# Symmetric soft-attention scores: their column blocks dealt round the four row tiles, six blocks mirrored

## The chip, the cores and the metric

The kernel runs on one core of a Trainium2 chip. The metric is the device time of one execution in microseconds (us). The core has five engines that run their own instruction streams and meet at semaphores: TensorE (PE, matrix products and transposes, results in eight PSUM banks), VectorE (DVE), ScalarE (ACT), GpSimd (POOL) and SyncE (SP, which starts the transfers).

## The reference

Sixteen graphs of 512 nodes and 384 features go through two blocks of two attention layers each. The first block's layers (0 and 1, called soft here) are the ones that change (in short form):

```python
u = jnp.einsum('bid,bjd->bij', h, h) / temper
a = jax.nn.softmax(u, axis=-1)
delta = a * adjacency_matrix
attn = delta / (jnp.sum(delta, axis=-1, keepdims=True) + 1e-10)
hl, hs, hr = h @ wl.T + b_l, h @ ws.T + b_s, h @ wr.T + b_r
ctx = (attn * upper) @ hl + diag(attn) * hs + (attn * lower) @ hr
h = relu((ctx - mean) / sqrt(var + 1e-12) * g + beta)
```

The score matrix u is h times its own transpose, hence symmetric: block (i, j) is the transpose of block (j, i). The second block's layers (2 and 3) weigh left and right products of their own; each block adds its result to x.

## The kernel before

**Pairs and sections.** Graphs go in eight pairs, b = 0 and 1. Seven pairs run in a hardware loop, the eighth is written out behind it (`turns`). Each engine walks the same list of sections (`sections`, line 42), each named by a letter, b and the layer l, and does its own part of each in that order. In a soft layer T transposes h, E makes the scores u, F makes softmax and the values, H the products hs, D transposes the attention, K the context and its statistics, L normalises it, and R (layers 1 and 3) applies gain and bias and adds to x. E is drawn ahead so that TensorE has work while other engines end the other graph's layer. Around the soft scores the order is E(1,0), L(0,0), F(1,0); then E(0,1), L(1,0), F(0,1); then E(1,1), L(0,1), R(0,1), F(1,1); and at the loop's end E(0,0) of the next pair, L(1,3), R(1,3), the jump, F(0,0). Every engine keeps this order: what stands behind a waiting instruction on its engine waits too.

**Scores.** A score job U is one row tile t of 128 rows in one bank. All products are split in a high and a low part, three matrix products for each of three feature chunks, nine per job (`split_product`, L419). Tile t computes the columns from its diagonal block to the right, at least 256: 512, 384, 256 and 256 columns. The blocks below the diagonal are mirrored: ScalarE copies blocks above the diagonal of tiles 0 and 1 into the tiles `upper` and `lower` (L622, L625), and TensorE transposes five of them back into the banks (`complete_scores`, L438) right behind V0, the first value product of F. So block (3, 2) alone is computed twice.

**Softmax.** VectorE takes each row tile's maximum (`row_max`, rmax L724, then nmax L726), ScalarE the exponential (L588), which also sets the bank free. Row tile 0 is complete without mirroring, and its maximum is taken in E; the others follow in F, behind which VectorE adds the bias to the eight value products V0 to V7 (L691), masks with the adjacency (L777) and takes the diagonal apart. V4 to V7 take the banks of U0 to U3, so they wait for the exponentials. In H VectorE makes `hs` (L822) of four more products, whose banks D's transposes (L520) take again.

**Sections L and R.** L is four ScalarE operations (L673) that wait for VectorE's offset (L882). In R VectorE multiplies by the gain (L888), POOL adds (L993), VectorE adds to x (L893).

Of the kernel before, what the change touches and what calls it, by code (L numbers as in the profile page):

```python
# [29 lines left out]
ACT = mybir.ActivationFunctionType  # L30
# [4 lines left out]
P = 128  # L35
# [3 lines left out]
MIN_COLS = 256  # L39
# [49 lines left out]
def program(nc, x, adj, adj_t, wl, bl, ws, bs, wr, br, ln_w, ln_b, w_left, w_right, w_lin, b_lin, ln_a, ln_b2, norm_t, out):  # L89
# [9 lines left out]
    def keys(section, layers, n, loop=LOOP):  # L99
        return [(b, l, i) for s, b, l in loop if s == section and l in layers for i in range(n)]  # L100
# [39 lines left out]

    ROW_KEYS = [(b, l, t) for s, b, l in LOOP if l in SOFT and s in "EF" for t in ([0] if s == "E" else range(1, NT))]
    V_KEYS = [(b, l, i) for k, b, l, i in jobs if k == "V"]

    with ExitStack() as ctx:
# [3 lines left out]
        def signal(name, k, step=1, ahead=0):  # L148
            return Signal(ctx, nc, name, k, step, ahead)
# [54 lines left out]

        full = {k: signal("full_" + k, ROW_KEYS if k == "U" else [(b, l, i) for kk, b, l, i in jobs if kk == k], 1,
                          {"T": NC, "U": 1}.get(k, 0))
                for k in ("T", "U", "M", "V", "HS", "D", "C", "UL", "UR")}
        row1_done = signal("row1_done", keys("E", SOFT, 1), 1, 1)

# [5 lines left out]
        htlo_done = signal("hTlo_done", keys("T", BOTH, NC), 1, NC)  # L215
        max_done = signal("max_done", ROW_KEYS, 1, 1)
        nmax_done = signal("nmax_done", ROW_KEYS, 1, 1)
        above_done = signal("above_done", keys("E", SOFT, 2), 1, 2)
        exp_done = signal("exp_done", keys("F", BOTH, NT))
# [174 lines left out]
        def _(pe):  # L394
# [43 lines left out]
            def complete_scores(b, l, it):  # L438


                pe.wait_ge(above_done.sem, above_done.at(e_turn(it, b, l), (b, l, 1)))
                for t in range(1, NT):
                    dst = bank[bank_of[("U", b, l, t)]]

                    for j in range(min(t, NT - 2)):
                        ins = pe.transpose(dst[:, j * P:(j + 1) * P], (upper, lower)[j][:, t - 1 - j, :], ident[:, :])
                    ins.then_inc(full["U"].sem, 1)

            def run(s, b, l, it, last):
                soft = l in SOFT  # L450
                for job in jobs_of(s, b, l):
# [11 lines left out]
                    if kind == "U":  # L463
                        if i == 0:
                            wait_h(b, l, it)
                        cols = slice(i * P, (i + 1) * P)
                        to = slice(min(i * P, S - MIN_COLS), S)
                        dst = open_bank(job, it, last)
                        ins = split_product(dst[:, to], [(hthi[b][:, c, cols], htlo[b][:, c, cols], hthi[b][:, c, to], htlo[b][:, c, to])
                                                         for c in range(NC)])  # L470
                        if i == 0:
                            ins.then_inc(full["U"].sem, 1)
                        if i == 1:
                            ins.then_inc(row1_done.sem, 1)
                    if kind == "M":
# [78 lines left out]
            pe.wait_ge(const_done, 3)  # L554
            turns(pe, run, [*full.values(), row1_done])

# [5 lines left out]
        def _(act):  # L562
# [23 lines left out]
            def softmax_exp(b, l, t, it):  # L586
                act.wait_ge(nmax_done.sem, nmax_done.at(e_turn(it, b, l) if t == 0 else it, (b, l, t)))
                act.activation(e[:, t, :], source_of("U", b, l, t)[:, :], ACT.Exp, bias=vecs["nmax"][:, b, l, t:t + 1],  # L588
                               scale=SCALE, accum_out=vecs["esum"][:, b, l, t:t + 1]).then_inc(exp_done.sem, 1)
# [5 lines left out]
            def run(s, b, l, it, last):  # L595
# [20 lines left out]
                if s == "E" and soft:  # L616


                    act.wait_ge(alo_done.sem, alo_done.at(it if (b, l) == (0, 0) else it - 1, (1, 3, NT - 1)))

                    act.wait_ge(full["U"].sem, full["U"].at(it, (b, l, 0)))
                    act.activation(upper[:, 0:NT - 1, :], source_of("U", b, l, 0)[:, P:S].rearrange("p (j q) -> p j q", q=P),  # L622
                                   ACT.Copy).then_inc(above_done.sem, 1)
                    act.wait_ge(row1_done.sem, row1_done.at(it, (b, l, 0)))
                    act.activation(lower[:, 0:NT - 2, :], source_of("U", b, l, 1)[:, 2 * P:S].rearrange("p (j q) -> p j q", q=P),  # L625
                                   ACT.Copy).then_inc(above_done.sem, 1)
                if s == "F" and soft:
# [53 lines left out]
        def _(dve):  # L681
# [62 lines left out]
            def run(s, b, l, it, last):  # L744
# [9 lines left out]
                if s == "T":  # L754
                    for c in range(NC):
                        dve.wait_ge(relu_done.sem, relu_done.at(it, (b, l, c)))
                        dve.tensor_copy(hthi[b][:, c, :], htf[:, relu_done.index[(b, l, c)] % HRING, :]).then_inc(hthi_done.sem, 1)  # L757
                if s == "E" and soft:

                    dve.wait_ge(above_done.sem, above_done.at(it, (b, l, 0)))  # L760
                    row_max(b, l, 0, it)
                if s == "E" and not soft:
# [4 lines left out]
                if s == "F" and soft:  # L767
                    if l == 0:
                        dve.wait_ge(adj_in[b].sem, adj_in[b].at(it - 1, "a"))
                    for t in range(1, NT):  # L770
                        row_max(b, l, t, it)
# [272 lines left out]
```

## Time and profile before

| what | value |
|---|---|
| median of 3 runs (lowest to highest) | 2728.29 us (2728.08 to 2732.36) |
| span of the profiled execution | 2731.4 us |
| PE busy | 2595.0 us (95%), 14816 products and transposes |
| DVE, POOL, ACT busy | 1950.0 (71%), 1505.6 (55%), 1179.4 (43%) |
| granted TensorE clock, mean | 0.988 of full speed |

The span is from the first to the last instruction; the page gives no other time of that execution. Busy time of PE counts products that overlap in its pipeline, so 95% does not mean that TensorE is never late; the time of a product is better read from the starts of two neighbours. The chain that ended last is followed back from the end, at each step to what released the step, so it names the engine that sets the time at each moment. A wait is put down to the releaser that came last; "issue" means that the trace shows none.

### The profile page before, as it was taken

The page shows a single profiled execution, that of the slowest core. Times are in us where ns is not written, and L with a number is a line of the kernel's source. Part 1 is how long each engine was busy: PE and PEld are TensorE (multiplying, and loading weights), DVE is VectorE, ACT ScalarE, POOL GpSimd, SP SyncE. Part 2 cuts the span into 40 slices and gives each one's busy share as a digit, 9 for nine tenths or more (in the row PEclk, how much of TensorE's full clock was granted, in tenths as well). Part 3 has the DMA queues.
Part 4 walks back from the last instruction along what each step waited for, and adds up shares of the span by engine and source line. Part 5 has one row for each costly group of instructions (what it writes and reads, how often), then busy time and mean ns, then how long its engine had stood idle before and what let it go on. Part 6 is the DMA issues. An engine that isn't in the chain of part 4 may idle for free.

```text
span 2731.4 us, 44232 instructions
## 1 busy us (share of the span) xinstructions
PE 2595.0 (95%) x14816; PEld 2432.2 (89%) x14816; DVE 1950.0 (71%) x4484; ACT 1179.4 (43%) x2116; POOL 1505.6 (55%) x1485
## 2 busy tenths in 40 slices
PE   7999989999899998999989999899998999999997
PEld 7989889899798998989989899898998989999896
DVE  5785767857678577785677856778577785787756
ACT  3434444344444444344434444344443344443443
POOL 4565455654556544565545655556554565545645
PEclk9999999999999999999999999999999999999999
DMA  4110221101211012110121101211012110120111
GB/s 152 36 32 17 71 97 36 36 22 63 96 36 36 30 63 88 36 36 30 63 88 36 36 30 64 88 36 35 30 64 88 36 35 30 63 94 28 35 30 32
DMA packets 88585, 140.03 MB, mean 51 GB/s; under 512 B 4848, under 2 KB 71920, under 8 KB 88304
## 3 DMA queue, kind: packets, MB, share of 16 engines
q1 hardware_dynamic: 88304, 136.60, 15.4%
q8 instruction: 138, 2.26, 0.3%
q14 instruction: 143, 1.17, 0.1%
HBM read 124.00 MB, written 12.58 MB: 50 GB/s over the span
## 4 chain that ended last, share of the span: by engine, by line
PE 69%; DVE 17%; issue 6%; ACT 4%; POOL 3%; DVEq 0%; ACTq 0%; POOLq 0%
PE bank L419 65%; DVE n L888 2%; DVE x L893 2%; PE bank L461 2%; DVE e L777 2%; DVE biased L691 1%; DVE vlo L765 1%; PE bank L520 1%; ACT n L673 1%; DVE stats L710 1%; DVE rmax L724 1%; DVE n L893 1%; ACT whi L566 1%; POOL linlo L918 1%; DVE stats L859 1%
## 5 line engine op out<-in xcount | busy, mean ns | idle before, releaser
L419 PE MATMUL bank<-whi,hThi 128*128 128x384 f32 x1536 | 528.1, 344 | 40.2 <-ACT e L588 27.4
L419 PE MATMUL bank<-whi,hTlo 128*128 128x384 f32 x1536 | 522.8, 340 | 0.0
L419 PE MATMUL bank<-wlo,hThi 128*128 128x384 f32 x1536 | 522.8, 340 | 0.0
L918 POOL TENSOR_TENSOR vlo<-biased,vhi 128x384 fp32r<-128x384 f32 x256 | 263.7, 1030 | 290.4 <-ACT vhi L571 290.4
L937 POOL TENSOR_TENSOR hTlo<-hTf,hThi 128x512 fp32r<-128x512 f32 x192 | 251.7, 1320 | 208.5 <-DVE hThi L757 208.5
L419 PEld LDWEIGHTS bank<-whi,hThi 128*128 128x128 f32 x1536 | 294.0, 191 | 47.8 <-ACT e L588 32.1
L419 PEld LDWEIGHTS bank<-wlo,hThi 128*128 128x128 f32 x1536 | 294.4, 192 | 1.5
L419 PEld LDWEIGHTS bank<-whi,hTlo 128*128 128x128 f32 x1536 | 293.8, 191 | 0.0
L419 PE MATMUL bank<-hThi,vhi 128*128 128x256 f32 (+2 forms) x768 | 252.8, 329 | 27.7 <-issue 19.3
L974 POOL TENSOR_TENSOR e<-e,lower 128x128 f32<-128x128 f32 x128 | 93.5, 730 | 318.0 <-DVE e L805 318.0
L913 POOL TENSOR_TENSOR wlo<-wraw,whi 128x1152 fp32r<-128x1152 f32 x99 | 261.9, 2675 | 7.2 <-ACT whi L566 7.2
L419 PE MATMUL bank<-hTlo,vhi 128*128 128x256 f32 (+2 forms) x768 | 250.9, 327 | 0.0
L419 PE MATMUL bank<-hThi,vlo 128*128 128x256 f32 (+2 forms) x768 | 250.2, 326 | 0.0
L673 ACT ACTIVATE n<-n,off,rs 128x384 f32<-128x384 f32 x256 | 160.3, 697 | 182.7 <-DVE off L882 182.7
L571 ACT ACTIVATE vhi<-biased 128x384 fp32r<-128x384 f32 x256 | 134.0, 524 | 242.9 <-DVE biased L691 242.9
L419 PE MATMUL bank<-vhi,attThi 128*128 128x384 f32 x640 | 220.7, 345 | 13.0 <-DVE attTlo L840 10.3
L757 DVE CAST hThi<-hTf 128x512 fp32r<-128x512 f32 x192 | 125.5, 674 | 146.1 <-ACT hTf L611 80.0
L419 PE MATMUL bank<-hThi,whi 128*128 128x512 f32 x576 | 228.0, 396 | 0.3 <-issue 0.2
L419 PE MATMUL bank<-hThi,wlo 128*128 128x512 f32 x576 | 227.5, 395 | 0.0
L419 PE MATMUL bank<-hTlo,whi 128*128 128x512 f32 x576 | 227.4, 395 | 0.0
L859 DVE BATCH_NORM_STATS2 stats<-n 128x6 f32<-128x384 f32 x256 | 143.5, 561 | 115.2 <-ACT n L668 110.8
L691 DVE TENSOR_TENSOR biased<-bank,bias 128x384 f32<-128x384 f32 x384 | 210.7, 549 | 9.9 <-PE bank L419 5.4
(111 smaller groups left out, 6610.5 us busy)
## 6 DMA issues: line engine op xcount, KB each, us to landing
adj<-in_adj_dram SPq DMA_DIRECT2D x16, 1024.0 KB, 8.0
adjT<-in_adj_t_dram SPq DMA_DIRECT2D x16, 1024.0 KB, 10.2
x<-in_x_dram SPq DMA_DIRECT2D x32, 384.0 KB, 4.5
out_dram<-n SPq DMA_DIRECT2D x32, 384.0 KB, 3.2
wraw<-in_L_gnn_Wl_dram SPq DMA_DIRECT2D x17, 576.0 KB, 3.9
wraw<-in_L_gnn_Wr_dram SPq DMA_DIRECT2D x17, 576.0 KB, 4.1
wraw<-in_L_gnn_Ws_dram SPq DMA_DIRECT2D x17, 576.0 KB, 4.5
wraw<-in_L_gnn_W_left_dram SPq DMA_DIRECT2D x16, 576.0 KB, 4.9
```

The source lines that it names most:

```text
L419: ins = pe.matmul(dst, a, c, start=(k == 0), stop=(k == total - 1))
L461: ins = pe.transpose(dst[:, t * P:(t + 1) * P], n[:, t, i * P:(i + 1) * P], ident[:, :])
L571: act.activation(dst, biased[:, biased_done.index[(b, l, i)] % RING, :], ACT.Copy).then_inc(vhi_done.sem, 1)
L673: act.activation(n[:, t, :], n[:, t, :], ACT.Identity, bias=vecs["off"][:, b, l, t:t + 1], scale=vecs["rs"][:, b, l, t:t + 1]).then_inc(no ...
L691: dve.tensor_tensor(biased[:, biased_done.index[(b, l, i)] % RING, :], source_of("V", b, l, i)[:, 0:D], bias[:, slot, :], ALU.add).then_in ...
L757: dve.tensor_copy(hthi[b][:, c, :], htf[:, relu_done.index[(b, l, c)] % HRING, :]).then_inc(hthi_done.sem, 1)
L859: dve.bn_stats(stats[:, t, :], n[:, t, :]).then_inc(stats_done.sem, 1)
L893: dve.scalar_tensor_tensor(out=dst[:, t, :], in0=n[:, t, :], scalar=0.0, in1=xs[b][:, t, :], op0=ALU.max, op1=ALU.add).then_inc(resid_done ...
L913: pool.tensor_tensor(wlo[:, s], wraw[:, s], whi[:, s].bitcast(F32), ALU.subtract).then_inc(wlo_done[s].sem, 1)
L918: pool.tensor_tensor(dst, biased[:, biased_done.index[(b, l, i)] % RING, :], hi.bitcast(F32), ALU.subtract).then_inc(vlo_done.sem, 1)
L937: pool.tensor_tensor(htlo[b][:, c, :], htf[:, relu_done.index[(b, l, c)] % HRING, :], hthi[b][:, c, :].bitcast(F32), ALU.subtract).then_in ...
L974: pool.tensor_tensor(blk, blk, lower[:, t, :], ALU.add).then_inc(scores_done.sem, 1)
```

## The change

Row tiles now compute the column blocks 0 to 2, 1 to 3, 2 and 3, and 0 and 3 (384, 384, 256 and 256 columns), each pair of blocks once. The products of tile 3 read and write two blocks that lie apart. Six blocks are mirrored: each tile lacks one or two, tile 0 too. ScalarE copies from all four tiles, two blocks of tiles 0 and 1, one of tiles 2 and 3, each when its own tile is done. Row tile 0's maximum moves from E to F. The core of the diff:

```diff
-    ROW_KEYS = [(b, l, t) for s, b, l in LOOP if l in SOFT and s in "EF" for t in ([0] if s == "E" else range(1, NT))]
+    ROW_KEYS = keys("F", SOFT, NT)
+
+
+    OWN = [(0, 1, 2), (1, 2, 3), (2, 3), (0, 3)]
+    MIRRORED = [(0, 1), (0, 2), (1, 2), (1, 3), (2, 3), (3, 0)]
...
-        row1_done = signal("row1_done", keys("E", SOFT, 1), 1, 1)
+        own_done = signal("own_done", keys("E", SOFT, NT), 1, NT)
...
-        above_done = signal("above_done", keys("E", SOFT, 2), 1, 2)
+        above_done = signal("above_done", keys("E", SOFT, NT), 1, NT)
...
-                pe.wait_ge(above_done.sem, above_done.at(e_turn(it, b, l), (b, l, 1)))
-                for t in range(1, NT):
+                pe.wait_ge(above_done.sem, above_done.at(e_turn(it, b, l), (b, l, NT - 1)))
+                for t in range(NT):
                     dst = bank[bank_of[("U", b, l, t)]]
-
-                    for j in range(min(t, NT - 2)):
-                        ins = pe.transpose(dst[:, j * P:(j + 1) * P], (upper, lower)[j][:, t - 1 - j, :], ident[:, :])
+                    for k, (i, j) in enumerate(MIRRORED):
+                        if j == t:
+                            ins = pe.transpose(dst[:, i * P:(i + 1) * P], (upper, lower)[k // NT][:, k % NT, :], ident[:, :])
                     ins.then_inc(full["U"].sem, 1)
...
-                        to = slice(min(i * P, S - MIN_COLS), S)
+                        step = OWN[i][1] - OWN[i][0]
+
+                        def own(a):
+                            return a.rearrange("p (t q) -> p t q", q=P)[:, OWN[i][0]:OWN[i][-1] + 1:step, :]
+
                         dst = open_bank(job, it, last)
-                        ins = split_product(dst[:, to], [(hthi[b][:, c, cols], htlo[b][:, c, cols], hthi[b][:, c, to], htlo[b][:, c, to])
-                                                         for c in range(NC)])
-                        if i == 0:
-                            ins.then_inc(full["U"].sem, 1)
-                        if i == 1:
-                            ins.then_inc(row1_done.sem, 1)
+                        split_product(own(dst[:, :]), [(hthi[b][:, c, cols], htlo[b][:, c, cols], own(hthi[b][:, c, :]), own(htlo[b][:, c, :]))
+                                                       for c in range(NC)]).then_inc(own_done.sem, 1)
...
-                    act.wait_ge(full["U"].sem, full["U"].at(it, (b, l, 0)))
-                    act.activation(upper[:, 0:NT - 1, :], source_of("U", b, l, 0)[:, P:S].rearrange("p (j q) -> p j q", q=P),
-                                   ACT.Copy).then_inc(above_done.sem, 1)
-                    act.wait_ge(row1_done.sem, row1_done.at(it, (b, l, 0)))
-                    act.activation(lower[:, 0:NT - 2, :], source_of("U", b, l, 1)[:, 2 * P:S].rearrange("p (j q) -> p j q", q=P),
-                                   ACT.Copy).then_inc(above_done.sem, 1)
+                    for t in range(NT):
+                        held = [k for k, (i, j) in enumerate(MIRRORED) if i == t]
+                        first = MIRRORED[held[0]][1]
+                        place = (upper, lower)[held[0] // NT][:, held[0] % NT:held[-1] % NT + 1, :]
+                        act.wait_ge(own_done.sem, own_done.at(it, (b, l, t)))
+                        act.activation(place, source_of("U", b, l, t)[:, first * P:(first + len(held)) * P].rearrange("p (j q) -> p j q", q=P),
+                                       ACT.Copy).then_inc(above_done.sem, 1)
...
-                if s == "E" and soft:
-
-                    dve.wait_ge(above_done.sem, above_done.at(it, (b, l, 0)))
-                    row_max(b, l, 0, it)
...
-                    for t in range(1, NT):
+                    for t in range(NT):
                         row_max(b, l, t, it)
```

The order of ScalarE's instructions from E(1,1) to F(1,1) (`bank4` to `bank7` hold U0 to U3, L673 and L678 are section L), before:

```order
L622 ACTIVATE upper<-bank4 128x384
L624 REGISTER_ALU
L625 ACTIVATE lower<-bank5 128x256
L671 REGISTER_ALU
L673 ACTIVATE n<-n,off,rs 128x384 x4
L588 ACTIVATE e,esum<-bank4,nmax 128x512
```

and now:

```order
L630 ACTIVATE upper<-bank4 128x256
L630 ACTIVATE upper<-bank5 128x256
L630 ACTIVATE lower<-bank6 128x128
L630 ACTIVATE lower<-bank7 128x128
L676 REGISTER_ALU
L678 ACTIVATE n<-n,off,rs 128x384 x4
```

Four copies instead of two stand ahead of L's four operations, the last of them from the bank of row tile 3.

VectorE's order at the same place (`off` is the offset that L waits for, the two lines with x4 are section R), before:

```order
L882 SCALAR_TENSOR_TENSOR off<-mv,rs 128x4
L760 REGISTER_ALU
L724 TENSOR_REDUCE rmax<-bank4 128x1
L726 TENSOR_SCALAR nmax<-rmax 128x1
L885 REGISTER_ALU
L888 TENSOR_TENSOR n<-n,gb 128x384 x4
L893 SCALAR_TENSOR_TENSOR x0<-n,x0 128x384 x4
L723 REGISTER_ALU
L724 TENSOR_REDUCE rmax<-bank5 128x1
L726 TENSOR_SCALAR nmax<-rmax 128x1
```

and now:

```order
L883 SCALAR_TENSOR_TENSOR off<-mv,rs 128x4
L886 REGISTER_ALU
L889 TENSOR_TENSOR n<-n,gb 128x384 x4
L894 SCALAR_TENSOR_TENSOR x0<-n,x0 128x384 x4
L728 REGISTER_ALU
L729 TENSOR_REDUCE rmax<-bank4 128x1
L731 TENSOR_SCALAR nmax<-rmax 128x1
L728 REGISTER_ALU
L729 TENSOR_REDUCE rmax<-bank5 128x1
L731 TENSOR_SCALAR nmax<-rmax 128x1
```

The maximum of row tile 0 (`bank4`) has moved from ahead of R to behind it.

VectorE's order at the loop's end, across the jump (COMPARE_AND_BRANCH; behind it stands F(0,0) of the last pair, which is written out), before:

```order
L882 SCALAR_TENSOR_TENSOR off<-mv,rs 128x4
L724 TENSOR_REDUCE rmax<-bank4 128x1
L726 TENSOR_SCALAR nmax<-rmax 128x1
L888 TENSOR_TENSOR n<-n,gb 128x384 x4
L893 SCALAR_TENSOR_TENSOR n<-n,x1 128x384 x4
L295 REGISTER_ALU
L295 COMPARE_AND_BRANCH
L724 TENSOR_REDUCE rmax<-bank5 128x1
L726 TENSOR_SCALAR nmax<-rmax 128x1
L724 TENSOR_REDUCE rmax<-bank6 128x1
```

and now:

```order
L883 SCALAR_TENSOR_TENSOR off<-mv,rs 128x4
L889 TENSOR_TENSOR n<-n,gb 128x384 x4
L894 SCALAR_TENSOR_TENSOR n<-n,x1 128x384 x4
L299 REGISTER_ALU
L299 COMPARE_AND_BRANCH
L729 TENSOR_REDUCE rmax<-bank4 128x1
L731 TENSOR_SCALAR nmax<-rmax 128x1
L729 TENSOR_REDUCE rmax<-bank5 128x1
L731 TENSOR_SCALAR nmax<-rmax 128x1
L729 TENSOR_REDUCE rmax<-bank6 128x1
```

Here it has moved from ahead of the jump to behind it.

## Rows read from the trace of the kernel before

**Rows 1.** The page's chain that ended last, by engine.

```profile
PE 69%; DVE 17%; issue 6%; ACT 4%; POOL 3%; DVEq 0%; ACTq 0%; POOLq 0%
```

**Rows 2.** Chain in order of time, 391 to 484.5: start, us, what.

```profile
409.83 0.55 PE bank L446 x5
...
470.05 14.11 PE bank L419 x78
...
484.18 0.04 ACT lower L625
...
484.46 0.55 ACT n L673
```

**Rows 3.** The same chain, 460 to 520.

```profile
486.39 2.54 DVE n L888 x2
...
508.77 0.48 DVE hs L822
```

**Rows 4.** Timeline of PE, 508 to 513: start, us, instruction, [idle before <-releaser].

```profile
509.30 0.66 PE L520 MATMUL bank<-ident,lower 128*128 128x128 f32 x4 [0.82 <-DVE hs L822]
```

**Rows 5.** Timeline of PE, 480 to 488.6, first product of each job.

```profile
480.32 0.39 PE L419 MATMUL bank<-hThi 128*128 128x512 f32 x1
...
482.40 0.33 PE L419 MATMUL bank<-hThi 128*128 128x384 f32 x1
...
483.98 0.28 PE L419 MATMUL bank<-hThi 128*128 128x256 f32 x1
...
485.05 0.28 PE L419 MATMUL bank<-hThi 128*128 128x256 f32 x1
...
486.13 0.34 PE L419 MATMUL bank<-whi,hThi 128*128 128x384 f32 x1
```

**Rows 6.** Timeline of ACT, 482.4 to 487.

```profile
482.60 0.49 ACT L622 ACTIVATE upper<-bank 128x384 f32<-128x384 f32 x1 [9.13 <-PE bank L419]
484.18 0.39 ACT L625 ACTIVATE lower<-bank 128x256 f32<-128x256 f32 x1 [1.09 <-PE bank L419]
484.46 2.50 ACT L673 ACTIVATE n<-n,off,rs 128x384 f32<-128x384 f32 x4
```

**Rows 7.** Timeline of DVE, 482 to 487.5.

```profile
483.92 0.16 DVE L882 SCALAR_TENSOR_TENSOR off<-mv,rs 128x4 f32<-128x4 f32 x1
...
485.26 2.38 DVE L888 TENSOR_TENSOR n<-n,gb 128x384 f32<-128x384 f32 x3 [0.30 <-ACT n L673]
```

**Rows 8.** Timeline of DVE, 490 to 493.3.

```profile
492.37 0.68 DVE L724 TENSOR_REDUCE rmax<-bank 128x1 f32<-128x512 f32 x1
...
493.18 0.69 DVE L724 TENSOR_REDUCE rmax<-bank 128x1 f32<-128x512 f32 x1
```

**Rows 9.** Timeline of DVE, 424.2 to 428.7, the end of F(1,0) and H(1,0).

```profile
426.02 0.56 DVE L822 TENSOR_TENSOR hs<-bank,bias 128x384 f32<-128x384 f32 x1 [0.33 <-PE bank L419]
427.58 0.56 DVE L822 TENSOR_TENSOR hs<-bank,bias 128x384 f32<-128x384 f32 x1 [1.00 <-PE bank L419]
```

**Rows 10.** Timeline of DVE, 366 to 374, behind the loop's jump.

```profile
368.99 0.69 DVE L724 TENSOR_REDUCE rmax<-bank 128x1 f32<-128x512 f32 x1 [2.15 <-issue]
...
372.79 0.15 DVE L726 TENSOR_SCALAR nmax<-rmax 128x1 f32<-128x1 f32 x1 [2.28 <-issue]
```

**Rows 11.** Timeline of PE, 367 to 371.8, V5 of F(0,0).

```profile
370.73 0.69 PE L419 MATMUL bank<-whi,hThi 128*128 128x384 f32 x1 [2.90 <-ACT e L588]
```

**Rows 12.** Timeline of PE, 492.5 to 493.5, V4 of F(1,1).

```profile
492.92 0.34 PE L419 MATMUL bank<-whi,hThi 128*128 128x384 f32 x1
```

**Rows 13.** Chain in order of time, 350 to 700.

```profile
366.84 1.93 issue
```

**Rows 14.** Waits of all engines: who waited for whom, us in total, times, longest.

```profile
DVE nmax L726 <- issue: 16.7, 6, 3.4
```

**Rows 15.** Stretches of PE: us, busy (count), granted clock, DMA share, GB/s.

```profile
371.00:376.00 5.00, 5.00 (x16) 0.50 1.02 336
```

**Rows 16.** Timeline of PE, 536 to 542, before the scores of F(0,2).

```profile
539.54 0.36 PE L419 MATMUL bank<-hThi,vhi 128*128 128x256 f32 x1 [1.84 <-issue]
```

More of the change, by code:

```diff
@@ L205, in program @@
         full = {k: signal("full_" + k, ROW_KEYS if k == "U" else [(b, l, i) for kk, b, l, i in jobs if kk == k], 1,
-                          {"T": NC, "U": 1}.get(k, 0))
+                          {"T": NC}.get(k, 0))
                 for k in ("T", "U", "M", "V", "HS", "D", "C", "UL", "UR")}
-        row1_done = signal("row1_done", keys("E", SOFT, 1), 1, 1)
+        own_done = signal("own_done", keys("E", SOFT, NT), 1, NT)
         masks_done = ctx.enter_context(nc.semaphore("masks_done"))
@@ L215, in program @@
         htlo_done = signal("hTlo_done", keys("T", BOTH, NC), 1, NC)
-        max_done = signal("max_done", ROW_KEYS, 1, 1)
-        nmax_done = signal("nmax_done", ROW_KEYS, 1, 1)
-        above_done = signal("above_done", keys("E", SOFT, 2), 1, 2)
+        max_done = signal("max_done", ROW_KEYS)
+        nmax_done = signal("nmax_done", ROW_KEYS)
+        above_done = signal("above_done", keys("E", SOFT, NT), 1, NT)
         exp_done = signal("exp_done", keys("F", BOTH, NT))
@@ L554, in _ @@
             pe.wait_ge(const_done, 3)
-            turns(pe, run, [*full.values(), row1_done])
+            turns(pe, run, [*full.values(), own_done])
         def source_of(kind, b, l, i):
@@ L586, in softmax_exp @@
             def softmax_exp(b, l, t, it):
-                act.wait_ge(nmax_done.sem, nmax_done.at(e_turn(it, b, l) if t == 0 else it, (b, l, t)))
+                act.wait_ge(nmax_done.sem, nmax_done.at(it, (b, l, t)))
                 act.activation(e[:, t, :], source_of("U", b, l, t)[:, :], ACT.Exp, bias=vecs["nmax"][:, b, l, t:t + 1],
```

## Prediction

> **What bounds the kernel now.** I read the page's chain first: TensorE (PE) holds 69% of it, VectorE (DVE) 17% [rows 1]. So a saving on TensorE counts only where the chain runs over TensorE, and the question is over which engine it runs at each place where soft scores are made. I call these a (E(1,0), then F(1,0)), b (E(0,1), F(0,1)), c (E(1,1), then L(0,1), R(0,1), F(1,1)) and d (E(0,0) at the loop's end, behind it L(1,3), R(1,3) and the jump, then F(0,0) of the next pair). a, b and c occur 8 times each, d 7 times, of which 6 go through the jump; F(0,0) of the first pair has its scores ahead of the loop.
>
> Next I read the chain piece by piece over one pair. Through a and b it is products all the way, 78 in one piece up to 484.16, with the five mirror transposes as a piece of 0.55 us [rows 2]. At c it leaves TensorE in the middle of the scores: at 484.18 it is ScalarE's copy `lower` (L625), then ScalarE's normalising of section L (L673) [rows 2], VectorE's gains of section R, everything VectorE does in F, down to `hs`, and only then TensorE again [rows 3], at transposes that had waited 0.82 us for `hs` [rows 4]. The reader is to see that a short copy is on the chain there because something long is queued behind it.
>
> **The change part by part.** *Fewer columns.* Row tile 0 is started at 480.32, tile 1 at 482.40, tile 2 at 483.98, tile 3 at 485.05, and V0 at 486.13 [rows 5]: nine products of 512 columns take 2.08 us, of 384 1.58, of 256 1.07 to 1.08. Tile 0 falls from 512 to 384: -0.50 us. Tiles 1 to 3 keep their widths. *One more transpose:* 0.55 / 5 [rows 2] = +0.11. Where TensorE is the chain this is -0.39 us.
>
> *Four copies for two, released by four tiles.* Copies of 384 and 256 columns last 0.49 and 0.39 us [rows 6], 0.105 per 128 columns, so one of 128 columns is worked out as 0.28. A copy starts 0.20 us behind the end of its products (482.40 to 482.60, 483.98 to 484.18, [rows 5, 6]). Before, ScalarE was through with them after tile 1. Now its last copy waits for tile 3, and section L is queued behind it. At c: tile 3 ends at 486.13 - 0.50 = 485.63, the last copy runs from 485.83 to 486.11, and L, which started 0.11 before the end of the copy ahead of it [rows 6], starts at 486.00, not 484.46: +1.54 us. The offset that L also needs was there at 484.08, and the first gain waited for L (0.30 us of idle time, released by L673) [rows 7], so nothing else sets its start. Who waits: VectorE's gains, POOL's additions, the residuals, and behind them in VectorE's own order every row maximum, exponential and bias of F(1,1).
>
> *Row maximum 0 moved.* It was taken in E, in c between the offset at 483.92 and the gain at 485.26, in idle time [rows 7]; now it stands in F as the first of four. From one row maximum to the next is 492.37 to 493.18, 0.81 us [rows 8].
>
> Now the places. **a and b:** VectorE enters F 0.81 us of work heavier, TensorE 0.11, so VectorE falls 0.70 us back against TensorE. Cover: it waits 0.33 and 1.00 us for the last two `hs` products [rows 9], 1.33 in all; 0.63 is left. L's lateness costs nothing here, as no section R follows and the layer's output is wanted only at the next T. If that cover were gone, the loss would be what is left of 0.81. So -0.39 each, 16 times, and once more for the first pair: 17 x -0.39 = -6.6 us.
>
> **c:** the chain moves by 1.54 + 0.81 = +2.35 us, 8 times: +18.8. TensorE's own saving is inside the 1.54. It gets a wait that it did not have: V4 takes the bank of U0, which exponential 0 empties. Row maximum 0 now starts at 492.37 + 1.54 = 493.91, and a product that waits for an exponential starts 1.74 us behind the start of its row maximum (368.99 to 370.73 at d [rows 10, 11]), so at 495.65; V4's place was 492.92 [rows 12], now 492.53. TensorE had reached the `hs` transposes at 509.30 - 0.82 = 508.48 [rows 4], 15.56 behind V4; now that is 511.21, and `hs` is there for 509.30 + 2.35 = 511.65. So this wait of 3.1 us adds nothing, with 0.44 us to spare.
>
> **d:** the chain goes through VectorE's jump [rows 13], and L there waits for the offset, long after the scores, so late copies cost nothing. Only row maximum 0 is added behind the jump: 0 to +0.81. The upper end holds in the last pair, which has no jump. In the other six, VectorE stands still twice: 2.15 us before the first row maximum and 2.28 before a later small operation [rows 10], each with no releaser ("issue"), and the second 16.7 us in 6 times [rows 14]. If that second stop ends at a time fixed by the jump, the extra maximum hides in it (0); if its length starts when VectorE gets there, it costs 0.81. I take the middle, 0.41: 0.81 + 6 x 0.41 = +3.3.
> The Trainium skill, "Runtime: NRT & Kernel Launch", Instruction fetch mechanics, says that a taken branch outside the pages held forces a fetch, and that the sequencer fetches the next page while it runs the current one. The trace agrees that the stops stand behind the jump; by that rule d would cost nothing in the six, and the sum would be 2.5 us lower.
>
> *Products over two separate blocks.* Tile 3 now reads and writes columns 0 to 127 and 384 to 511. No row shows a product in two pieces. Below: nothing saved, the columns are 256 as before. Above: two pieces as separate 128-column operations, 0.11 each [rows 2], 0.22 for 0.12 per product (1.08 / 9 [rows 5]): +0.10 x 9 = +0.9 us a section. I take 0, by the nearest row, the 256-column product.
>
> **Sum:** -6.6 + 18.8 + 3.3 = +15.5 us. The profiled execution spans 2731.4 us, 3.1 above the median of the runs (2728.29), so 2746.9 against its own time, 2743.8 against the median.
>
> **Rivals.** *Two pieces are dear.* +0.9 us at a and b on the chain (17 x 0.9) and at c, where the last copy comes later by as much (8 x 0.9): +22 more, 2766 us. For it: no row excludes it. Against: pieces of 128 columns are long. The Trainium skill, "SBUF — State Buffer", Door 1: The DMA port swizzle, says that non-contiguous access patterns in PSUM slow matmuls significantly; no run here shows it, and by that rule this rival would be the case.
>
> *The clock falls at c.* At d a wait of 2.90 us [rows 11] is followed by a stretch with a granted clock of 0.50, 1.2 GHz, in which 16 products take 5.00 us [rows 15], 0.31 each where full speed gives 0.18 (1.58 / 9 [rows 5]). The new 3.1 us wait at c may do the same. Sixteen such products cost 16 x 0.13 = 2.1 us more, against 0.44 us to spare, and TensorE's way to the `hs` transposes holds shorter waits that would shrink: 0 to 1.7 us each. At 1.3 it is +10, 2754 us. The Trainium skill, "TensorE: Matmul & The Clock Gate", Part 1, says an idle TensorE falls to half clock and gets full clock back only after sustained work; the trace agrees at d, and by that rule this rival's condition is met at c.
>
> *The next wait absorbs it.* Behind c, TensorE stops 1.84 us before the scores of F(0,2) [rows 16]. If that stop stayed where it is, c would cost 2.35 - 1.84 = 0.5, and the sum would be -6.6 + 4 + 3.3 = +0.7: no change, 2729 us. Against: what it waits for is made by VectorE and ScalarE behind R(1,1), which moves with the chain.
>
> *TensorE decides everywhere* (faster). If gains and row maxima at c and d had slack after all, every section would give its 0.39: 32 x -0.39 = -12.5, 2716 us. For it: PE at 69% of the chain. Against: the chain runs through L, R and F there [rows 2, 3]. It decides once c costs nothing and d nothing but its last pair.
>
> **How the numbers follow.** Forecast 0.68, dear pieces 0.07, clock 0.12, absorbed 0.08, TensorE everywhere 0.05. What a measurement of this kernel can tell from no change is 0.2%, 5.5 us. Slower: 0.68 + 0.07 + 0.12 = 0.87; same 0.08; faster 0.05. The forecast's own range is 2739 to 2749 (d from nothing to its whole price, the last copy 0.2 us either way at c); with the clock above and part of the absorption below, 2734 to 2757.
>
> **What the changed profile would show.** Nine products of tile 0 in 1.58 us and of tile 3 in 1.08 with six transposes at 0.11; at c the first normalising of L behind a fourth copy, about 4.1 us behind the start of tile 1 where it was 2.06; a new TensorE wait of about 3 us for ACT e at V4 of c; at a and b no wait of TensorE before the `hs` transposes; at d the wait at V4 instead of V5. I am wrong if L at c starts no later, if products of tile 3 take over 0.15 us each, or if TensorE waits for VectorE at a and b.

## The result, and the profile after

The changed kernel takes 2746.68 us (median of 4 runs, 2745.07 to 2747.99), the kernel before beside it 2728.51 us: a ratio of 1.0059, 95% interval [1.0046, 1.0071]. By the medians the change makes the kernel slower by 18.2 us, by the ratio on record by 16.1; the forecast was 2743.8 us, 15.5 slower. One execution of the kernel before, of 11190 us beside experiments 5 to 7, is left out of the ratios. The profiled execution spans 2744.4 us where that of before spanned 2731.4.

The page first, with the columns of the page before: busy time of the engines, the chain that ended last by engine, and the costliest group of products with the idle time ahead of it.

```profile
PE 2590.8 (94%) x14848; PEld 2444.4 (89%) x14848; DVE 1949.3 (71%) x4484; ACT 1194.5 (44%) x2180; POOL 1505.8 (55%) x1485
...
PE 69%; DVE 17%; issue 6%; ACT 4%; POOL 3%; DVEq 0%; ACTq 0%; DMA 0%; POOLq 0%; SPq 0%
...
L423 PE MATMUL bank<-whi,hThi 128*128 128x384 f32 x1536 | 533.8, 348 | 69.0 <-ACT e L592 54.6
```

The chain's shares are those of [rows 1]; the shares cannot show a change of 0.6%. TensorE is busy 4 us less, which says nothing yet, as three profiles of the kernel before lie between 2588.1 and 2595.1 us. But the kernel is longer, so TensorE waits more, and the last row names where: for ScalarE's exponential, 54.6 us. The same row of the page before has half of that:

```profile
L419 PE MATMUL bank<-whi,hThi 128*128 128x384 f32 x1536 | 528.1, 344 | 40.2 <-ACT e L588 27.4
```

The chain in order of time over the same pair as [rows 2, 3] (start, us, what):

```profile
394.37 17.73 PE bank L423 x105
412.09 0.65 PE bank L450 x6
...
471.98 15.71 PE bank L423 x96
...
488.49 1.30 ACT n L678 x2
489.81 2.54 DVE n L889 x2
492.36 2.25 DVE x L894 x2
...
495.88 0.61 DVE rmax L729
496.61 0.70 DVE rmax L729
497.43 0.70 DVE rmax L729
498.26 0.70 DVE rmax L729
```

At a and b the chain still runs over TensorE, with six mirror transposes in 0.65 us where five took 0.55. At c it now runs through all four row tiles of scores before it leaves TensorE at 487.7 for section L, and VectorE's part of it holds four row maxima where it held three. The timelines there (start, us, instruction, idle time before it and its releaser): TensorE's, the first products of tiles 0, 1 and 3 and of V0; then ScalarE's and VectorE's.

```profile
482.24 0.33 PE L423 MATMUL bank<-hThi 128*128 128x384 f32 x1
...
483.80 0.33 PE L423 MATMUL bank<-hThi 128*128 128x384 f32 x1
...
486.43 0.28 PE L423 MATMUL bank<-hThi 128*128 128x256 f32 x1
...
487.51 0.34 PE L423 MATMUL bank<-whi,hThi 128*128 128x384 f32 x1
```

```profile
486.63 0.28 ACT L630 ACTIVATE lower<-bank 128x128 f32<-128x128 f32 x1 [0.68 <-PE bank L423]
487.71 0.28 ACT L630 ACTIVATE lower<-bank 128x128 f32<-128x128 f32 x1 [0.80 <-PE bank L423]
487.88 2.50 ACT L678 ACTIVATE n<-n,off,rs 128x384 f32<-128x384 f32 x4
```

```profile
485.85 0.16 DVE L883 SCALAR_TENSOR_TENSOR off<-mv,rs 128x4 f32<-128x4 f32 x1
488.69 3.67 DVE L889 TENSOR_TENSOR n<-n,gb 128x384 f32<-128x384 f32 x4 [2.67 <-ACT n L678]
...
495.80 0.68 DVE L729 TENSOR_REDUCE rmax<-bank 128x1 f32<-128x512 f32 x1
```

Tile 0 takes 1.56 us where it took 2.08 [rows 5], the four tiles 5.27 where they took 5.81. L starts 5.64 us behind the first product, 4.08 behind that of tile 1, where it was 4.14 and 2.06 [rows 5, 6]; its offset had been ready for 1.9 us, and the first gain waits 2.67 us for L where it waited 0.30 [rows 7]. The first row maximum in F starts 7.92 us behind L, as before (492.37 - 484.46 = 7.91, [rows 6, 8]): nothing between them takes any of the lateness up.

### The profile page after: what moved, and what is told of

It is laid out like the page before. It is cut to its first block, busy times and chain, and to the rows that moved or that the text cites. A ratio compares the mean times of both kernels' runs of the same rounds, so it can differ in the third digit from the quotient of the medians.

```text
span 2744.4 us, 44293 instructions
## 1 busy us (share of the span) xinstructions
PE 2590.8 (94%) x14848; PEld 2444.4 (89%) x14848; DVE 1949.3 (71%) x4484; ACT 1194.5 (44%) x2180; POOL 1505.8 (55%) x1485
## 4 chain that ended last, share of the span: by engine, by line
PE 69%; DVE 17%; issue 6%; ACT 4%; POOL 3%; DVEq 0%; ACTq 0%; DMA 0%; POOLq 0%; SPq 0%
PE bank L423 66%; DVE n L889 2%; DVE x L894 2%; PE bank L465 2%; DVE e L778 2%; DVE vlo L766 1%; DVE biased L696 1%; ACT n L678 1%; PE bank L524 1%; DVE rmax L729 1%; DVE stats L715 1%; DVE n L894 1%; ACT whi L570 1%; POOL linlo L919 1%; DVE stats L860 1%
## 5 line engine op out<-in xcount | busy, mean ns | idle before, releaser
L423 PE MATMUL bank<-whi,hThi 128*128 128x384 f32 x1536 | 533.8, 348 | 69.0 <-ACT e L592 54.6
L678 ACT ACTIVATE n<-n,off,rs 128x384 f32<-128x384 f32 x256 | 160.2, 697 | 167.8 <-DVE off L883 167.8
L696 DVE TENSOR_TENSOR biased<-bank,bias 128x384 f32<-128x384 f32 x384 | 210.7, 549 | 14.9 <-PE bank L423 11.6
## 6 DMA issues: line engine op xcount, KB each, us to landing
adjT<-in_adj_t_dram SPq DMA_DIRECT2D x16, 1024.0 KB, 10.1
```

The lines of the kernel that those rows point to most:

```text
L423: ins = pe.matmul(dst, a, c, start=(k == 0), stop=(k == total - 1))
L678: act.activation(n[:, t, :], n[:, t, :], ACT.Identity, bias=vecs["off"][:, b, l, t:t + 1], scale=vecs["rs"][:, b, l, t:t + 1]).then_inc(no ...
L696: dve.tensor_tensor(biased[:, biased_done.index[(b, l, i)] % RING, :], source_of("V", b, l, i)[:, 0:D], bias[:, slot, :], ALU.add).then_in ...
```

## How the trace was read by places

For each of the 32 soft sections I took the time from the first score product to the first product of section K, the end of the softmax's way (28.50 us before at a and b, 32.24 at c). Three profiles of the kernel before and two of the changed one exist, with spans of 2731.4, 2727.8 and 2727.9, and of 2744.4 and 2744.8 us. Their means, changed less before:

| place | forecast, us | measured, us |
|---|---|---|
| a and b, 16 times | -6.2 | -7.0 (-0.44 each, spread 0.01) |
| first pair | -0.4 | +2.4 |
| c, 8 times | +18.8 | +18.6 (2.17 to 2.42 each) |
| last pair's d | +0.8 | +0.8 |
| six d behind the jump | +2.5 | -1.8 (single ones from -0.9 to +0.1 against the first profile of before) |
| layer 2, half clock | 0 | +3.0 (less than the scatter, below) |
| sum | +15.5 | +16.0 (spans: 2744.6 - 2729.0 = 15.6) |

The six d scatter by as much in profiles of one kernel (below), so no part of the change is seen there, and the other rows sum to 17.8 us. The first pair scatters too: its section takes 34.08, 35.01 and 33.74 us in the kernel before, 36.66 and 36.73 in the changed one.

## Experiments

The ratios are to the kernel before, run beside each: 2730.34 us for experiments 1 to 4, 2731.78 for 5 to 7.

**1. Late copy alone.** The kernel before; the copy `lower` waits for tile 3.

```diff
-                        if i == 1:
+                        if i == NT - 1:
                             ins.then_inc(row1_done.sem, 1)
```

> The kernel before (512-column row 0, two copies, row maximum 0 in E), with one edit: the copy `lower` waits for the products of row tile 3 instead of tile 1. Theory (the copy's place in ScalarE's order is what costs at c): at c `lower` runs behind tile 3 (486.13 + 0.20, 0.39 long), so section L starts 2.15 us later there, and everything on VectorE's chain behind it too: 8 x 2.15 = +17.2 us. The weights' split of the first pair stands behind the same copy on ScalarE, so the first V comes about 2.2 us later: +2.2. a, b and d: nothing. Sum +19.4 us against the kernel before, ratio 1.0071. Rival 1 (the loss of the changed kernel comes from the moved row maximum and the sixth transpose): within 2 us of the kernel before, L late at c but the first K product of F there where it was. Rival 2 (the wait behind c takes it up): c gives 0.3 us each, sum about +4.6 us.

Measured: 2755.22 us, ratio 1.0091 [1.0077, 1.0105], about 25 us slower. At c each section is 2.17 to 2.21 us longer, sum 17.5 where 17.2 was expected; a and b stand within 0.01 us. ScalarE's timeline at c, the scores starting at 486.62:

```profile
492.63 0.39 ACT L625 ACTIVATE lower<-bank 128x256 f32<-128x256 f32 x1 [3.24 <-PE bank L419]
492.92 2.50 ACT L673 ACTIVATE n<-n,off,rs 128x384 f32<-128x384 f32 x4
```

One copy of 0.39 us, put behind the wrong tile, costs eight times 2.2 us, and no row maximum or transpose was touched: so rival 1 falls; rival 2 falls too, as TensorE still waits 1.9 us ahead of F(0,2). The total is 5 us over the expectation. In the first pair V0 starts at 31.42, 2.3 us behind the mean of three profiles of the kernel before (29.15), as expected; but TensorE has waited 4.4 us for it, its granted clock is 0.53 from 30 to 36 us, and the section is 3.9 us longer. In layer 2 this profile has some 6 us more (below).

**2. Row maximum 0 alone.** The kernel before, with the maximum in F.

```diff
-                if s == "E" and soft:
-
-                    dve.wait_ge(above_done.sem, above_done.at(it, (b, l, 0)))
-                    row_max(b, l, 0, it)
...
-                    for t in range(1, NT):
+                    dve.wait_ge(above_done.sem, above_done.at(e_turn(it, b, l), (b, l, 0)))
+                    for t in range(NT):
                         row_max(b, l, t, it)
```

> The kernel before, with one edit: row maximum 0 of the soft scores is taken in F as the first of four, as in the changed kernel, instead of in E. Theory: at c the 0.81 us of one maximum more stand on VectorE's chain ahead of the exponentials, 8 x 0.81 = +6.5 us; in the last pair's d, without a jump, another 0.8; in the six d behind the jump nothing, as the second stop takes it up; at a and b nothing, as VectorE has over 1.3 us of cover there. Sum +7.3 us, ratio 1.0027. Rival 1 (the six d pay their 0.41 each, as predicted): +9.7 us. Rival 2 (at c the maximum is hidden and the late copy is everything): +0.8 us or less, with the first K product at c where it was.

Measured: 2741.94 us, ratio 1.0048 [1.0034, 1.0062], 11.6 us slower, 4 more than expected. By places: c 0.70 to 0.90 each, sum 6.1 (6.5 expected); the last d 0.77; the six d +0.3 in all; a and b 0.0. Rival 2 falls at c, rival 1 at d. In layer 2 this profile has 4.6 us more than the mean of before, as much as what is over.

**3. L ahead of the last two copies.** The changed kernel; at c the copies of tiles 2 and 3 stand behind L's four operations (`copy_above` is the loop of copies as a function).

```diff
+                    copy_above(b, l, (0, 1) if (b, l) == (1, 1) else range(NT), it)
...
                         act.activation(n[:, t, :], n[:, t, :], ACT.Identity, bias=vecs["off"][:, b, l, t:t + 1],
                                        scale=vecs["rs"][:, b, l, t:t + 1]).then_inc(norm_done.sem, 1)
+                    if (b, l) == (0, 1):
+                        copy_above(1, 1, (2, 3), it)
```

> The changed kernel, with one edit: at c alone, ScalarE does section L(0,1) between the copies of tile 1 and tile 2, so that L does not wait for row tile 3. Theory: L then starts when its offset is there, about 3.8 us behind the start of the scores and not 5.64, so c gives back 1.86 us, 8 x 1.86 = -14.9 us against the changed kernel; what is left at c is about 0.5 us (the moved maximum less the little that L comes earlier than before); the last two copies run behind L's four tiles, still ahead of what needs them. About 2732 us, ratio to the kernel before 1.0012. Rival 1 (the moved maximum or the transposes are what costs, not L): no change from the changed kernel, 2747 us. Rival 2 (the copies now come too late for the mirror transposes, which hold TensorE): L early, but TensorE waits for ScalarE's copy at c, and half or less of the gain is seen, 2740 us.

Measured: 2732.78 us, ratio 1.0005 [0.9996, 1.0014], so 13.9 us under the changed kernel by the medians. c is 0.47 to 0.70 us longer than before, 1.80 less each than in the changed kernel. ScalarE at c (scores start at 480.61), then TensorE's transposes:

```profile
483.93 0.39 ACT L605 ACTIVATE upper<-bank 128x256 f32<-128x256 f32 x1 [1.11 <-PE bank L423]
484.41 2.51 ACT L681 ACTIVATE n<-n,off,rs 128x384 f32<-128x384 f32 x4
486.83 0.42 ACT L605 ACTIVATE lower<-bank 128x128 f32<-128x128 f32 x2
```

```profile
487.45 0.27 PE L450 MATMUL bank<-ident,lower 128*128 128x128 f32 x1
487.56 0.60 PE L450 MATMUL bank<-ident,upper 128*128 128x128 f32 x4
```

L starts 3.80 us behind the scores. The two copies end at 487.25, 0.2 us ahead of the transposes, which carry no idle time: behind L they are still in time, by little. This run and the first one settle the largest term from both sides.

**4. The first pair's weights ahead of the last two copies.** The changed kernel.

```diff
+            def split_first(w, l, it):
+                split_w(w, l, it)
+                if w == 2:
+                    copy_above(0, 0, (2, 3), it)
...
+                    copy_above(b, l, (0, 1) if last is None else range(NT), it)
```

> The changed kernel, with one edit: in the first pair alone (scores made ahead of the loop), ScalarE splits the weights of the first section ahead of the copies of tiles 2 and 3. Theory (my step for the first pair missed that the split is queued behind the copies): the first V comes about 2.6 us earlier than in the changed kernel, once: -2.3 to -2.8 us, 2744 us, ratio to the kernel before 1.0057 where the changed kernel stands at 1.0066. Rival (the split waits for the weights' arrival and not for the copies): the first V where it is in the changed kernel, no change of the time. The first pair's stretch in the trace tells it better than the total.

Measured: 2743.85 us, ratio 1.0051 [1.0037, 1.0064], 2.8 us under the changed kernel by the medians (2.2 by the ratios); in the trace the first K product comes 3.1 us earlier than in the changed kernel. The rows that I had not read, ScalarE and TensorE ahead of the loop, in the kernel before (the last copy, the split of the weights, then V0):

```profile
24.04 0.39 ACT L625 ACTIVATE lower<-bank 128x256 f32<-128x256 f32 x1 [1.03 <-PE bank L419]
24.32 3.26 ACT L566 ACTIVATE whi<-wraw 128x1152 fp32r<-128x1152 f32 x3
...
28.43 0.60 PE L419 MATMUL bank<-whi,hThi 128*128 128x384 f32 x1 [2.28 <-POOL wlo L913]
```

in the changed kernel:

```profile
26.50 0.28 ACT L630 ACTIVATE lower<-bank 128x128 f32<-128x128 f32 x1 [0.80 <-PE bank L423]
26.68 3.26 ACT L570 ACTIVATE whi<-wraw 128x1152 fp32r<-128x1152 f32 x3
...
30.77 0.68 PE L423 MATMUL bank<-whi,hThi 128*128 128x384 f32 x1 [4.31 <-POOL wlo L914]
```

and with the split ahead:

```profile
24.84 3.26 ACT L570 ACTIVATE whi<-wraw 128x1152 fp32r<-128x1152 f32 x3
28.00 0.43 ACT L605 ACTIVATE lower<-bank 128x128 f32<-128x128 f32 x2
...
28.95 0.44 PE L423 MATMUL bank<-whi,hThi 128*128 128x384 f32 x1 [2.28 <-POOL wlo L922]
```

The split follows the copies at once and V0 follows the split by 4.1 us, in all three. V0 is at 30.77, and at 30.76 in a second profile of the changed kernel; in two more of the kernel before it is at 29.34 and 29.68, so on the means the changed kernel has it 1.6 us late. The rest of the first pair's 2.4 us, 0.8, lies between V0 and K. There the granted clock from 30 to 36 us is 0.72 in both profiles of the changed kernel, where TensorE has waited 4.3 us for V0; in the kernel before it is 0.84, 0.72 and 1.00, with the split ahead 1.00. So of the 3.1 us, 1.8 are V0's, and 1.3 lie behind it, where the clock stayed up.

**5. Both orders mended.** The edits of experiments 3 and 4 together.

```diff
+                    copy_above(b, l, (0, 1) if last is None or (b, l) == (1, 1) else range(NT), it)
```

> The changed kernel (384, 384, 256, 256 columns) with both orders of ScalarE mended: at c section L(0,1) between the copies of tile 1 and tile 2, and in the first pair the weights' split between them too. Theory (the losses add up place by place): against the kernel before, a and b -0.44 each, 16 times, -7.0; the first pair -0.5; c +0.54 each, 8 times, +4.3 (one row maximum more, 0.83, less the 0.3 that L comes earlier); the last pair's d +0.8; sum -2.4 us, ratio 0.9991, and -17 us against the changed kernel. Rival (the two orders overlap in their effect, or the total hangs on something else): -14 us or less against the changed kernel, at or above the kernel before. Spread that no edit of this study sets: where TensorE takes up layer 2 behind a wait it runs a varying while at half clock, up to 1.5 us in a pair either way.

Measured: 2729.43 us, ratio 0.9992 [0.9983, 1.0001], where 0.9991 was expected. The places: a and b -7.0 us, c +4.7 (4.3 expected), the last pair's d +0.8, the first pair +0.3 where -0.5 was expected, within its scatter. So the losses add up, and the deal of the change with its maximum in F is worth nothing that can be measured: of the 7.0 us of a and b, 5.5 are paid back at c and at the last d.

**6. Another deal.** Tile 0 keeps its four blocks, so its maximum stays in E.

```diff
-    OWN = [(0, 1, 2), (1, 2, 3), (2, 3), (0, 3)]
-    MIRRORED = [(0, 1), (0, 2), (1, 2), (1, 3), (2, 3), (3, 0)]
+    OWN = [(0, 1, 2, 3), (1, 2), (2, 3), (1, 3)]
+    MIRRORED = [(0, 1), (0, 2), (0, 3), (1, 2), (2, 3), (3, 1)]
```

> Another deal of the same ten blocks: row tile 0 computes all four of its blocks (512 columns), tiles 1 to 3 two each (blocks 1,2; 2,3; 1,3), six blocks mirrored as in the changed kernel; row 0 is complete in E, so its maximum stays in E. All four copies stand ahead of L and of the weights' split, as in the changed kernel. Theory: a and b -0.44 as in the changed kernel, -7.0; c only the late last copy, +1.5 each, +12; the first pair +2.6; d nothing; sum +7.6 us against the kernel before, ratio 1.0028, and some 9 us under the changed kernel, which is what the moved maximum costs. Rival 1 (the moved maximum is hidden): as the changed kernel, ratio 1.006. Rival 2 (the six transposes and four copies cost by themselves): a and b at or above the kernel before.

Measured: 2743.06 us, ratio 1.0037 [1.0023, 1.0051], 10.1 us slower by the ratio where 7.6 was expected, 0.2% under the changed kernel. a and b -0.39 each (the four tiles take 5.31 us, not 5.27), c +1.54 to +1.72, the six d nothing, the first pair +3.3: 0.7 us more than expected in each of a and b, c and the first pair. With the maximum in E, c is 0.76 us shorter than in the changed kernel, the same price as in experiment 2.

**7. That deal with both orders mended.** The edits of experiments 3, 4 and 6.

> The other deal (512, 256, 256, 256 columns, row maximum 0 in E) with both orders of ScalarE mended: L(0,1) and the first pair's weights' split between the copies of tile 1 and tile 2. Theory: against the kernel before a and b -0.44 each, -7.0; c -0.35 each, -2.8 (L starts when its offset is there, 3.80 us behind the start of the scores and not 4.15); the first pair -0.5; d nothing; sum -10.3 us, ratio 0.9962: faster than both kernels. Rival 1 (at c a wait behind L takes the gain): -7.5 us, 0.9972. Rival 2 (tile 0 with 512 columns makes the first copy and with it the mirror late again): ratio 1.000 or above.

Measured: 2725.10 us (10 runs), ratio 0.9973 [0.9963, 0.9982]: faster than both kernels, by 0.27% against the kernel before (7.4 us, 10.3 expected). c is 0.16 to 0.36 us shorter than before, a and b 0.39. ScalarE and VectorE at c (scores start at 478.18):

```profile
481.53 0.28 ACT L606 ACTIVATE upper<-bank 128x128 f32<-128x128 f32 x1 [0.58 <-PE bank L423]
481.98 2.51 ACT L687 ACTIVATE n<-n,off,rs 128x384 f32<-128x384 f32 x4 [0.17 <-DVE off L898]
```

```profile
481.78 0.16 DVE L898 SCALAR_TENSOR_TENSOR off<-mv,rs 128x4 f32<-128x4 f32 x1
481.86 0.69 DVE L740 TENSOR_REDUCE rmax<-bank 128x1 f32<-128x512 f32 x1
...
482.79 3.67 DVE L904 TENSOR_TENSOR n<-n,gb 128x384 f32<-128x384 f32 x4
```

L now waits for its offset and for nothing else, the maximum of tile 0 fills what would be VectorE's wait for L, and the gains follow without idle time. Its places sum to 9 us or a little more; 6.7 (medians) to 7.4 (ratio) are seen. Rival 1's number is the one that came out, but not for its reason, as c gave 2.1 of the 2.8 us expected of it.

**8 to 11. Second and third profiles of unchanged kernels.** The kernel before (2729.52 and 2729.62 us), the changed kernel (2746.55) and the deal of experiment 7 (2723.67), one execution each.

> The kernel before, unchanged, for a second profile of it. Theory: what differs between two profiles of one kernel is the length of the stops behind the jump at d (up to 0.9 us each) and the half clock in layer 2 (up to 1.5 us in a pair), so these places differ from the first profile by as much as the changed kernel's did, with no common sign, while a, b and c stand within 0.05 us. Rival: the places d and layer 2 repeat within 0.1 us, and then their differences in the changed kernel are the change's own.

> The changed kernel, unchanged, for a second profile of it. In question is layer 2's first section of the products hThi by vhi: there TensorE waits 2.2 us and then runs a while at half clock; from its first product to its sixty-first it takes 10.6 to 13.5 us, summed over the eight pairs 91.0 and 86.1 in two profiles of the kernel before, 91.3 in the changed kernel. Theory (the length of the half clock goes with a kernel's own timing): 91.3 again within 1 us, where the kernel before gives less on the mean. Rival (it scatters from one execution to the next in any kernel): a value anywhere from 86 to 94. In either case a, b and c repeat within 0.05 us and the six d scatter by up to 0.6 us each.

> The kernel before, unchanged, for a third profile of it, with the same question of layer 2. Theory (own timing): its eight sections sum to a value between those of the first two profiles, 86.1 to 91.0 us. Rival (scatter in any kernel): anywhere from 86 to 94; two profiles of one kernel already lie 5 us apart, which speaks for it.

> The deal with row 0 complete and both orders of ScalarE mended, unchanged, for a second profile of it. Its places gave 9.2 us against the kernel before and its median 6 to 7; its eight sections in layer 2 summed to 93.8 us, 2.8 above the first profile of the kernel before. Theory (own timing): 93.8 again within 1 us, so that part of its gain is given back there each time. Rival (scatter): anywhere from 86 to 94, and the difference of median and places is within what a median of a few runs can tell.

Measured, places: a and b repeat within 0.01 us and c within 0.2 in the kernel before. The six d of its three profiles differ by up to 0.9 us each; the changed kernel's two by up to 0.4. Over all profiles the six d sum, against the first of before, to -1.2 us on the mean of six with the maximum in F and to -0.8 on the mean of seven with it in E: the moved maximum costs nothing there.

Measured, layer 2: the eight sections sum to 91.0, 86.1 and 88.8 us in the kernel before (mean 88.6), 91.3 and 92.0 in the changed kernel, 93.8 and 92.9 in the deal with mended orders, 94.7 and 93.2 in experiments 1 and 2, and 89.5, 90.4, 90.5 and 90.6 in experiments 3 to 6. The two kernels profiled twice repeat their sums within 0.9 us, as the theory had it, but not their sections: those of one pair differ by up to 1.6 us between two profiles of the same kernel. So the sums' agreement may be chance. What differs is the clock. Stretches of TensorE behind the same wait of one pair (us, busy, granted clock, DMA share, GB/s), in the second profile of before:

```profile
539.40:544.40 5.00, 4.44 (x27) 1.00 0.96 342
544.40:549.40 5.00, 5.00 (x33) 1.00 0.03 12
```

in the second of the changed kernel:

```profile
543.80:548.80 5.00, 4.22 (x16) 0.70 0.97 330
548.80:553.80 5.00, 5.00 (x31) 0.96 0.08 26
```

and in the second of the deal with mended orders, one pair on:

```profile
873.50:878.50 5.00, 4.47 (x17) 0.62 0.97 335
878.50:883.50 5.00, 5.00 (x25) 0.70 0.03 12
```

TensorE has waited 1.9 us ahead of each (its weight loads 2.2). In the first case full speed (2.4 GHz) is granted throughout; in the others part of the ten us runs at the lower level (1.2 GHz), at the price of up to 2.8 us in a pair. The Trainium skill, "TensorE: Matmul & The Clock Gate", Part 1, says that the number of slow products at a kernel's start varies from run to run of one kernel; the traces show the like for these waits within a kernel, with the 5 us of scatter in the kernel before. What sets the length was not tried. So the 3 us that the changed kernel has more there are measured on two profiles against three, and it is open whether they are the change's.

## Why the prediction came out, step by step

- **c held.** L late by 1.50 us (forecast 1.54) and one maximum more (0.83 for 0.81): 2.33 for 2.35. Experiment 1 shows the late copy by itself, experiment 2 the maximum (0.77 on the mean), and experiment 3 takes the late copy's part back (1.80, as L then starts 0.3 us earlier than before the change).
- **a and b held**, -0.44 for -0.39: tile 0 gave 0.52 and not 0.50, and the four tiles 0.54 in all. VectorE's cover was enough, but shrank by more than was worked out: of the 1.33 us of waits [rows 9] one of 0.37 is left, at the last `hs`, where 0.63 was to be left.

```profile
429.95 0.56 DVE L823 TENSOR_TENSOR hs<-bank,bias 128x384 f32<-128x384 f32 x1 [0.37 <-PE bank L423]
```

- **The first pair failed.** The step "once more for the first pair" carried a saving over to a place with another neighbour. There ScalarE has the weights' split behind the copies, so it is the same mechanism as at c. It costs +2.4 us instead of giving 0.4: V0 is 1.6 us late, and 0.8 lie behind it, where the granted clock was lower on the mean (experiment 4).
- **The six d failed.** "I take the middle, 0.41" should have been the lower end, 0. The waits of VectorE for no releaser, in the changed kernel (us in total, times, longest):

```profile
DVE rmax L729 <- issue: 11.0, 6, 2.1
DVE nmax L731 <- issue: 10.3, 6, 2.0
```

The second stop is still met six times but sums to 10.3 us, not 16.7 [rows 14] (9.9 in the second profile of the changed kernel, 17.3 and 15.2 in two more of the kernel before). It is some 1.1 us less each, because VectorE gets to it one maximum later and it does not end later. The timeline of one of them shows it, the first stop and the second:

```profile
371.48 0.69 DVE L729 TENSOR_REDUCE rmax<-bank 128x1 f32<-128x512 f32 x1 [1.82 <-issue]
...
375.45 0.15 DVE L731 TENSOR_SCALAR nmax<-rmax 128x1 f32<-128x1 f32 x1 [1.62 <-issue]
```

From the first maximum to the end of the second stop are 3.97 us; before it was 3.80 [rows 10]. Over the six it is 3.8 to 4.3 us, 4.1 on the mean, and was 3.8 to 5.0, 4.3 on the mean, with one maximum less in between. So, as far as these rows show, the stop's end hangs on the jump, not on where VectorE is. The rule that the prediction cited from the Trainium skill ("Runtime: NRT & Kernel Launch", Instruction fetch mechanics), that a taken branch can force a fetch before execution goes on, priced this better than my middle; that the stop is a fetch, no run shows. TensorE's wait at d moved from V5 to V4 as forecast, and is 3.0 to 4.7 us long.

- **Layer 2 was not in the sum** at all; +3.0 us were measured, less than the scatter. The misses at the first pair and at the six d (+2.8, -2.5) nearly cancel: that is luck, and the total came out closer than its terms. The forecast fell short by 2.7 us by the medians, by 0.6 by the ratio.
- **Two-piece products** cost nothing: tile 3 takes 1.08 us in two blocks, as 256 neighbouring columns did [rows 5]. The Trainium skill, "SBUF — State Buffer", Door 1: The DMA port swizzle, says that any non-contiguous pattern in PSUM slows matmuls significantly. For blocks of 128 columns the measurement shows no slowing, and it decides.
- **The clock at c.** Its condition came true and its price didn't. TensorE at V4, and the stretches around it:

```profile
497.53 0.44 PE L423 MATMUL bank<-whi,hThi 128*128 128x384 f32 x1 [2.96 <-ACT e L592]
```

```profile
488.00:497.00 9.00, 6.58 (x41) 6.22 (x39) 8.24 (x11) 2.68 (x5) 5.13 (x4) 1.00 0.01 2
497.00:502.00 5.00, 4.47 (x17) 4.47 (x18) 4.79 (x13) 3.75 (x10) 1.56 (x2) 0.66 0.00 0
```

(busy times of PE, its weight loads, DVE, ACT, POOL; then clock, DMA share, GB/s.) After 2.96 us of waiting the granted clock is 0.66, and V5 comes 2.70 us behind V4 instead of 1.56. But the last transposes before `hs` start at 513.33 and those that wait for `hs` at 513.55, so 0.1 us of cover is left of the 0.44, because shorter waits on the way (before, 0.39 and 0.34 us for VectorE's biases) are gone. In the fourth pair the slow stretch was short, the last of the twelve products from V0 on came 1.55 us earlier than in this one (26.33 against 27.88 us behind the first score product), and c is 2.35 us longer there, 2.33 here: the clock's price at c is nothing.
- **The next wait** did not absorb c (the trace has the 1.9 us wait ahead of F(0,2) as before), and TensorE does not decide at c.

## What to carry to other kernels

Before adding a small operation to an engine's order, list what stands behind it in that order at each place where it is issued, the one-time start-up included: here copies of 0.28 us cost 1.5 us at each c, where the chain runs through the section L queued behind them, and nothing at a and b, where L is queued behind them too but nobody waits for it soon. Where the loss is one of order, put the waiting operation behind the urgent one, as long as its own reader is still ahead of it in time. A deal of work that is even in columns can still be worse than one that leaves the first tile complete, when that tile's next step fills another engine's idle time.

## What the runs showed that I had not expected

- The stretch at half clock behind one and the same 1.9 us wait of layer 2 differs by 1.6 us between two executions of one kernel in the same pair, and moves the sum of a whole run by 5 us, where the best deal of this study gains 7.
- A stop behind the jump does not end later when VectorE has one maximum more to do: its waits fell from 16.7 to 10.3 us in six.
- Two copies of 128 columns issued together last 0.42 us in all, where each alone behind its own tile lasts 0.28.
